# The first bias as a row of the first weight, one rectification per block, row copies on ScalarE

**Trace summary.** One profiled execution on the slowest core, in us unless ns is written; L12 is line 12 of the kernel. 1 busy time (PEld: TensorE's weight loads), 2 busy tenths in 40 slices (PEclk: granted clock), 3 DMA queues, 4 the chain that ended last, 5 costly groups with the idle time before them and its releaser, 6 DMA issues.

```text
span 402.9 us, 9197 instructions
## 1 busy us (share of the span) xinstructions
PE 305.3 (76%) x2602; PEld 282.4 (70%) x2602; DVE 235.5 (58%) x941; ACT 264.6 (66%) x641; POOL 244.7 (61%) x284
## 2 busy tenths in 40 slices
PE   1849989999999992969799967999888788770000
PEld 0639979879997991958799967899877776760000
DVE  4674278989988989588677871252212111211990
ACT  0568579687857875159978734978766666442882
POOL 5376255547556513077776446777777777771784
PEclk9957999999999996899999995999999999895555
DMA  4993000000000000021311001111111112215752
GB/s 114 276 323 86 2 1 2 2 28 26 1 26 26 2 2 27 0 71 55 107 55 47 29 31 50 48 53 55 53 52 50 54 55 52 54 54 174 236 150 78
DMA packets 18201, 26.22 MB, mean 65 GB/s; under 512 B 3952, under 2 KB 9616, under 8 KB 18160
## 3 DMA queue, kind: packets, MB, share of 16 engines
q1 hardware_dynamic: 13616, 16.41, 13.5%
q0 software_dynamic: 4544, 9.32, 7.8%
HBM read 16.86 MB, written 8.85 MB: 64 GB/s over the span
## 4 chain that ended last, share of the span: by engine, by line
PE 40%; DVE 19%; issue 11%; POOL 11%; ACT 8%; DMA 6%; SPq 1%; DVEq 1%; POOLq 0%; ACTq 0%
PE bank L1091 11%; PE bank L1081 11%; PE bank L831 4%; POOL rope_sb L474 4%; POOL y_rows L481 3%; DMA y_rows<-qphi,idx 3%; PE bank L857 3%; PE bank L792 3%; DVE zst L1174 2%; DVE w_sb L1699 2%; POOL rot L405 2%; DVE xn L1190 2%; PE bank L779 1%; ACT xn L653 1%; DVE yst L1174 1%
## 5 line engine op out<-in xcount | busy, mean ns | idle before, releaser
L709 ACT ACTIVATE qphi<-bank,b1T 128x128 f32<-128x128 f32 x284 | 81.6, 372 | 46.0 <-PE bank L1081 45.9
L1091 PE MATMUL bank<-w_sb,qphi 128*128 x568 | 81.1, 285 | 17.7 <-DVE qphi L1533 10.8
L474 POOL DMA_INDIRECT rope_sb<-xn_rows,idx x71 | 69.3, 976 | 36.3 <-issue 18.0
L481 POOL DMA_INDIRECT y_rows<-qphi,idx x71 | 70.9, 999 | 29.7 <-issue 16.8
L1091 PEld LDWEIGHTS bank<-w_sb,qphi 128*128 128x128 f32 x568 | 71.1, 195 | 24.8 <-issue 24.5
L1081 PE MATMUL bank<-qphi,w1c 128*128 128x128 f32 x568 | 78.4, 283 | 1.6 <-ACT w1c L701 0.9
L1081 PEld LDWEIGHTS bank<-qphi,w1c 128*128 128x128 f32 x568 | 71.5, 198 | 2.3 <-issue 1.2
L1533 DVE TENSOR_TENSOR qphi<-bank,b_all 128x128 f32<-128x128 f32 x71 | 20.7, 291 | 87.7 <-DMA y_rows<-qphi,idx 53.1
L701 ACT ACTIVATE w1c<-w_sb 128x512 f32 x71 | 45.8, 647 | 5.4 <-DVE words_i L1519 5.2
L857 PE MATMUL bank<-s_sb,qphi 128*128 128x144 f32 x256 | 35.5, 297 | 0.8 <-DVE att L1243 0.3
L857 PEld LDWEIGHTS bank<-s_sb,qphi 128*128 128x128 f32 x256 | 33.5, 197 | 2.7 <-DVE att L1243 1.2
(11 more groups left out here) (224 smaller groups left out, 561.2 us busy)
## 6 DMA issues: line engine op xcount, KB each, us to landing
w_sb<-in_w SPq DMA_DIRECT2D x1, 2048.0 KB, 11.1
xn_rows<-xn SPq DMA_DIRECT2D x8, 256.0 KB, 2.4
kphi<-y_rows SPq DMA_DIRECT2D x8, 256.0 KB, 3.3
w_sb<-y_rows SPq DMA_DIRECT2D x8, 256.0 KB, 3.9
out<-w_sb SPq DMA_DIRECT2D x8, 256.0 KB, 2.4
rope_sb<-xn_rows,idx POOLq DMA_INDIRECT x71, 2.6
y_rows<-qphi,idx POOLq DMA_INDIRECT x71, 2.3
x_sb<-in_x SPq DMA_DIRECT2D x1, 512.0 KB, 3.6
```

The costliest lines, as they stand in the source:

```text
L474: pool.indirect_dma_start(out=xg[:, k, :], out_offset=None, in_=xn_d[0:N // 2, :] if n < NBA else xn_d, in_offset=bass.IndirectOffsetOnAxi ...
L481: pool.indirect_dma_start(out=y_d, out_offset=bass.IndirectOffsetOnAxis(ap=idx[:, 1, n:n + 1], axis=0), in_=y_sb[:, k, :], in_offset=None) ...
L709: ins = act.activation(hid[:, n % 2, P * c:P * c + P], H_BANK[n % 2][:, P * c:P * c + P], ACT.Relu, bias=b1T[:, :].rearrange("p (x c) -> p ...
L1091: ins = pe.matmul(Y_BANK[n % 2][:, 0:E], hid[:, n % 2, P * c:P * c + P], w2_sb[:, bass.ds(e, 1), c, :].rearrange("p o f -> p (o f)"), star ...
```

**Starting point.**

| what | before |
|---|---|
| time, median of 3 runs (lowest to highest) | 404.74 us (404.56 to 404.76) |
| the profiled execution: its time / its span | 404.64 us / 402.9 us |
| busy share PE, DVE, ACT, POOL | 76%, 58%, 66%, 61% |
| L709 ACT rectification 128x128, x284 | 81.6 us, mean 372 ns |
| L701 ACT copy of the first weight 128x512, x71 | 45.8 us, mean 647 ns |
| L1524 DVE copy of the transposed rows 128x128, x71 | 20.3 us, mean 286 ns |
| L541 ACT exponential of a PSUM bank 128x512, x32 | 18.5 us, mean 598 ns |
| L474, L481 POOL gather and scatter, x71 each | 69.3 and 70.9 us, mean 976 and 999 ns |

**Reference program.**

```python
def _layernorm(x, axis=-1, eps=1e-05):
    m = jnp.mean(x, axis=axis, keepdims=True)
    v = jnp.var(x, axis=axis, keepdims=True)
    return (x - m) / jnp.sqrt(v + eps)
...
    # experts: D=128, H=512, O=128, E=8, TOPK=2; 4096 tokens
    probs = softmax(x_flat @ gate_w.T + gate_b)
    topk_vals, topk_idx = jax.lax.top_k(probs, TOPK)
    dense_gate = zeros.at[rows, topk_idx].set(topk_vals)
    h = jax.nn.relu(jnp.einsum('nd,edh->neh', x_flat, w1) + b1)
    y = jnp.einsum('neh,eho->neo', h, w2) + b2
    out_flat = jnp.einsum('ne,neo->no', dense_gate, y)
...
x = x + _layernorm(attention(_layernorm(x)))
x = x + _layernorm(experts(_layernorm(x)))
```

**Change tried.** The bias of the first product becomes row 127 of each expert's first weight, and entry 127 of each transposed row is 1. The other 127 rows of each weight are loaded and then have the weight's row 127 subtracted from them (the 127 remaining entries of a row sum to minus the entry left out). For that, row 127 is broadcast to all partitions into the space of the second weight, which is loaded after the subtraction. GpSimd does the eight subtractions of 127x512 within the step of chunk 0, in groups of three, two and three. ScalarE rectifies a block in one instruction of 512 columns without a bias, and copies the transposed rows instead of VectorE. The transposition of the biases (TensorE, ScalarE) goes away.

```diff
@@ -148,7 +148,8 @@
 
         w1_sb, w2_sb = sb("w1_sb", [P, NX, HID]), sb("w2_sb", [P, NX, HC, E])
         w1c = sb("w1c", [P, 2, HID])
-        b1_sb, b1T = sb("b1_sb", [NX * HC, P]), sb("b1T", [P, NX * HC])
+        xgT = sb("xgT", [P, XT, E])
+        w1_last = w2_sb[:, :, :, :].rearrange("p x c o -> p x (c o)")
         b2_all = sb("b2_all", [P, NX, E])
 
 
@@ -193,7 +194,6 @@
             return (flat if dt == F32 else flat.bitcast(dt)).rearrange("p (a b) -> p a b", a=a)
 
         xg = rope_sb[:, :, :].rearrange("p a f -> p (a f)").rearrange("p (n e) -> p n e", e=E)
-        xgT = carve(XT, E)
         hid, y_sb = carve(2, HID), carve(UN, E)
         XG_BANK, H_BANK, Y_BANK = (bank[1], bank[0]), bank[4:6], bank[6:8]
         IDX_A, IDX_B = bank[1], bank[2]
@@ -226,7 +226,7 @@
         zsd, ysd = sb("zsd", [P, 2, CH]), sb("ysd", [P, 2, CH])
 
         s = {k: sem(k) for k in (
-            "route_const", "sm_sub", "sm_exp", "masks", "ranked", "hot_ready", "placed", "rank_read", "z_bias", "y_bias", "b1_done", "b1_copied",
+            "route_const", "sm_sub", "sm_exp", "masks", "ranked", "hot_ready", "placed", "rank_read", "z_bias", "y_bias", "w1_shifted", "w1_bias",
             "idx_ready", "eb_ready", "xg_done", "xg_copied", "w1_ready", "h_done", "hid_ready",
             "y_done", "y_ready", "u_done", "f_var", "f_rstd", "f_norm",
             "o_ready", *(f"g_land{i}" for i in range(XR)), *(f"s_land{i}" for i in range(UN)),
@@ -287,11 +287,13 @@
             for dst, src in ((wo_sb[:, :], wo), (sm_sb[:, :], smask), (gw_sb[:, :], gate_w),
                              (gb_sb[:, :], gate_b.to_broadcast([P, NX]))):
                 sp.dma_start(dst, src).then_inc(S.ld_gate, 16)
-            sp.dma_start(b1_sb[:, :], b1.rearrange("e (c m) -> (e c) m", m=P)).then_inc(S.ld_b, 16)
             sp.dma_start(b2_all[:, :, :].rearrange("p x o -> p (x o)"),
                          b2.rearrange("x o -> (x o)").unsqueeze(0).to_broadcast([P, NX * E])).then_inc(S.ld_b, 16)
 
-            sp.dma_start(w1_sb[:, :, :], w1.rearrange("x p f -> p x f")).then_inc(S.ld_w, 16)
+            sp.dma_start(w1_last, w1[:, P - 1, :].unsqueeze(0).to_broadcast([P, NX, HID])).then_inc(S.ld_w, 16)
+            sp.dma_start(w1_sb[0:P - 1, :, :], w1[:, 0:P - 1, :].rearrange("x p f -> p x f")).then_inc(S.ld_w, 16)
+            sp.dma_start(w1_sb[P - 1:P, :, :], b1.unsqueeze(0)).then_inc(S.ld_w, 16)
+            sp.wait_ge(S.w1_shifted, NX)
             sp.dma_start(w2_sb[:, :, :, :], w2.rearrange("x (c p) o -> p x c o", p=P)).then_inc(S.ld_w, 16)
 
             def store(c, h):
@@ -343,6 +345,7 @@
             settle(pool.memset(mhalf[:, :], -0.5))
             pool.memset(s_sb[:, :], 0.0)
             pool.tensor_copy(ident16[:, :], ident[:, :]).then_inc(S.pool_const, 1)
+            pool.memset(xgT[:, :, :], 1.0).then_inc(S.w1_bias, 1)
             pool.memset(rot4[:, :, :, :, SLOTS - 1, :].rearrange("p t a g x -> p (t a g) x"), 0.0)\
                 .then_inc(S.slot_zero, 1)
 
@@ -368,6 +371,13 @@
                                     allow_small_or_imprecise_dtypes=True)
                 ins.then_inc(S.route_const, 1)
 
+            def shift_weights(experts):
+
+                pool.wait_ge(S.ld_w, 48)
+                for e in experts:
+                    pool.tensor_tensor(w1_sb[0:P - 1, e, :], w1_sb[0:P - 1, e, :], w1_last[0:P - 1, e, :],
+                                       ALU.subtract).then_inc(S.w1_shifted, 1)
+
             def power(src, dst, h, have, value, done):
 
                 pool.wait_ge(have, value)
@@ -437,10 +447,14 @@
                     add_rotated(c + 1, 0)
                 if nxt:
                     add_rotated(c + 1, 1)
+                if isinstance(c, int) and c == 0:
+                    shift_weights(range(3))
                 if prev:
                     add_x(c - 1, 1)
                 if nxt:
                     rot_low(c + 1, 0)
+                if isinstance(c, int) and c == 0:
+                    shift_weights(range(3, 5))
                 if prev:
                     power(yvp, yr, 1, S.y_var, 2 * c, S.y_rstd)
                 if nxt:
@@ -455,6 +469,8 @@
                     scale_v(c + 1, 0)
                 if nxt:
                     scale_v(c + 1, 1)
+                if isinstance(c, int) and c == 0:
+                    shift_weights(range(5, NX))
 
             step(-1, False, False, True)
             step(0, False, True, True)
@@ -583,8 +599,6 @@
                     copy_rot(c, 0, 1)
                     features_k(c, 1)
                     copy_rot(c, 1, 1)
-                    if isinstance(c, int) and c == 0:
-                        copy(T_BANK[:, 0:NX * HC], b1T[:, :], S.b1_done, 1, S.b1_copied)
                 if prev:
                     copy(T_BANK[:, :], attT[:, 1, :], S.at_done, 2 * c, S.at_copied)
                 if cur:
@@ -700,31 +714,40 @@
                     act.wait_ge(S.h_done, n - 1)
                 act.activation(w1c[:, n % 2, :], w1_sb[:, bass.ds(here, 1), :].rearrange("p o f -> p (o f)"),
                                ACT.Copy).then_inc(S.w1_ready, 1)
-                of[n] = here
 
             def rectify(n):
 
                 act.wait_ge(S.h_done, n + 1)
-                for c in range(HC):
-                    ins = act.activation(
-                        hid[:, n % 2, P * c:P * c + P], H_BANK[n % 2][:, P * c:P * c + P], ACT.Relu,
-                        bias=b1T[:, :].rearrange("p (x c) -> p x c", c=HC)[:, bass.ds(of[n], 1), c])
-                ins.then_inc(S.hid_ready, 1)
-
-            of, expert = {}, experts_of(act)
-            act.wait_ge(S.ld_w, 32)
+                act.activation(hid[:, n % 2, :], H_BANK[n % 2][:, :], ACT.Relu).then_inc(S.hid_ready, 1)
+
+            def take_rows(n):
+
+                act.wait_ge(S.xg_done, n + 1)
+                act.activation(xgT[0:P - 1, n % XT, :], XG_BANK[n % 2][0:P - 1, 0:E], ACT.Copy)\
+                    .then_inc(S.xg_copied, 1)
+
+            expert = experts_of(act)
+            act.wait_ge(S.ld_w, 64)
+            act.wait_ge(S.w1_shifted, NX)
+            act.wait_ge(S.w1_bias, 1)
             first_weight(0)
             root(zvp, zsd, 0, S.z_var, 2 * NC - 1, S.z_rstd)
             copy(T_BANK[:, :], x2T[:, 1, :], S.x2t_done, 2 * last, S.x2t_copied)
             z_normalise(last, 0, Z_BANK)
+            take_rows(0)
             first_weight(1)
             root(zvp, zsd, 1, S.z_var, 2 * NC, S.z_rstd)
+            take_rows(1)
             for n in range(NB):
                 rectify(n)
                 if n == NBA - 1:
                     first_weight(NBA)
+                    for m in range(NBA, NBA + 3):
+                        take_rows(m)
                 if n + 2 < NB and n + 2 != NBA:
                     first_weight(n + 2)
+                if n + 2 < NB and not NBA <= n + 2 <= NBA + 2:
+                    take_rows(n + 2)
                 if n == 0:
                     z_normalise(last, 1, S_BANK)
                 if n == 1:
@@ -948,8 +971,6 @@
                     if nxt and t == 5:
                         if cur:
                             pe.wait_ge(S.rt_copied, 8 * c + 7)
-                            if isinstance(c, int) and c == 0:
-                                pe.wait_ge(S.b1_copied, 1)
                         x_transposes(c + 1, 0)
                         x_transposes(c + 1, 1)
                         if not cur:
@@ -1109,8 +1130,6 @@
             of, expert = {}, experts_of(pe)
             step(-1, False, False, True)
             pe.wait_ge(S.xt_copied, 2)
-            pe.wait_ge(S.ld_b, 32)
-            pe.transpose(T_BANK[:, 0:NX * HC], b1_sb[:, :], ident[0:NX * HC, 0:NX * HC]).then_inc(S.b1_done, 1)
             pe.wait_ge(S.sorf_ready, 1)
             step(0, False, True, True)
             with pe.Fori(1, NC - 1) as c:
@@ -1122,7 +1141,7 @@
             out_project(last, 1, S_BANK)
             x2_transposes(last - 1, 1)
             pe.wait_ge(S.nu_read, 4 * NC)
-            pe.wait_ge(S.ld_w, 32)
+            pe.wait_ge(S.ld_w, 64)
             of[0] = expert(0)
             for n in range(NBA):
                 block_step(n)
@@ -1518,11 +1537,6 @@
                 link(dve.tensor_reduce(word_f[:, r0:r1], digits[:, r0:r1, :], AX.X, ALU.add))
                 dve.tensor_copy(words_i[:, r0:r1], word_f[:, r0:r1]).then_inc(S.eb_ready, 1)
 
-            def take_rows(n):
-
-                dve.wait_ge(S.xg_done, n + 1)
-                dve.tensor_copy(xgT[:, n % XT, :], XG_BANK[n % 2][:, 0:E]).then_inc(S.xg_copied, 1)
-
             def take_result(n):
 
                 e = expert(n)
@@ -1538,8 +1552,6 @@
 
             def blocks(n):
 
-                if n + 2 < NB:
-                    take_rows(n + 2)
                 if n >= 1:
                     take_result(n - 1)
 
@@ -1600,11 +1612,9 @@
             expert_words(0, NBA, bend_a)
             y_scale(c - 1, 1)
             z_statistics(last, 0)
-            dve.wait_ge(S.ld_b, 32)
```

(5 more changed lines are left out.)

**Predicted.** The prediction took GpSimd's gathers and scatters to bound the expert stage's second 47 blocks, 2.56 us per block. From 404.7 us it took 3 us off for the first blocks and added 1 us for subtractions: 402.7 us, 8 in 10 between 399.8 and 405.8.

**Effect.** The edit cost 16.2% of the run time.

| what | before | after |
|---|---|---|
| time, median (lowest to highest) | 404.75 us (404.56 to 404.87) | 470.97 us (470.04 to 471.24) |
| the profiled execution's span | 402.9 us | 468.8 us |
| ratio, 95% interval | | 1.1622 (1.1605 to 1.1639) |

The change costs 66.2 us.

A forecast was written before the change was run, and what follows sets the result against it.

The forecast's parts named there:

- The loads grow by 2 MB, before anything needs the weights.: Weight loads: 2 MB more to move, finished before any reader needs the weights; no time charged in the sum.
- The eight subtractions on GpSimd were to cost 1 us.: Chunk 0 step: about 10.6 us of subtractions, mostly in idle time; inverse deviations about 3 us late, mostly slack; 1 us charged.
- The shorter work of ScalarE was to return 3 us.: First 24 blocks: shorter rectification minus row copy saves 1.5 to 2 us, less TensorE idling 1 us more; 3 us off.
- The second 47 blocks were to stay as they are.: Expert stage: GpSimd's gathers and scatters set 2.56 us per block, untouched by the change; only the stretch's start could move.

**Why the prediction was wrong.**

The main cause of the 66.2 us is the load of the first weight. To leave row 127 free for the bias, the change loads 127 rows instead of 128, and that load ran at 25 to 26 GB/s with a DMA share of 0.06 to 0.07, about one of 16 engines, up to 109 us. GpSimd's first subtraction, in the middle of the attention's pipeline, waited 52.75 us for it, and from 80 to 110 us no engine worked. With all 128 rows loaded and the bias row written afterwards the kernel took 407.12 us, where the unedited change took 470.64 us on the same chip: 63.5 us by the shape of one load.

The Trainium skill, page "DMA: Bandwidth & Descriptors", section "Why a DMA increments its semaphore by 16 and not by 1", says that a transfer is spread over the largest number of engines, up to 16, that divides the slowest dimension of both of its ends, with 127 partitions on one engine as an example. The traces agree: the share of one sixteenth with 127 rows, no such stretch with 128, nor with 112 and 15.

**"The loads grow by 2 MB, before anything needs the weights."** This is the step that failed. The prediction counted bytes and took the rate for granted, and the change itself made something need the weights early: the subtractions. The kernel before with only its load cut into 127 rows and 1 row took 417.54 us (one execution) beside 417.25 us, and the changed kernel with all 128 rows loaded, which has the same early reader, took 407.12 us. So the slow load and the early reader are both needed.

**The eight subtractions on GpSimd were to cost 1 us.** Their length was well judged, 1.265 us each for a forecast of 1.33 us. With all 128 rows loaded they cost nothing that shows: the inverse deviation of chunk 0 came 2.6 us late, about the 3 us forecast, but the expert numbers were ready at 177.6 us with and without them, at the same clock. The slack was there in full.

**The shorter work of ScalarE was to return 3 us.** This term was wrong too. The sizes held, 0.60 us for the rectification and 0.27 us for a row copy. But the saving was added up from busy time, and at two starts a result is waited for in ScalarE's order: the first row copy stands behind a normalisation, and before the second 47 blocks the next weight stands behind three row copies. With all 128 rows loaded the first product of the first block began 1.84 us later, and it ran with TensorE's clock at its lower level (granted clock 0.50 from 182 to 184 us, where the kernel before has 1.00). Most of that was made up by the second list of indices, which came 0.34 us later; from there to the last scatter the second 47 blocks took 1.3 us longer. This kernel took 407.12 us, 2.3 us above the one before; with the copies put back on VectorE too it took 404.18 us, 0.6 us below it (ratio 0.9978, 0.9958 to 0.9999). So moving the copies cost 2.9 us, and the rest of the change won some 0.6 us, hardly clear of the noise; which part of the rest won it was not tried.

**The second 47 blocks were to stay as they are.** Their period did: in the kernel after, a scatter and a gather still take 0.99 and 0.97 us, each after 0.30 us of issue. Their start was expected to move with the routing alone; the order of ScalarE's work in it was not looked at, and it is there that time was lost.

So the distance of 470.64 us from 404.82 us on that chip, 65.8 us, divides into 63.5 for the load and 2.9 for the copies, less 0.6. These are steps from one kernel to the next, so they add up by themselves. Without the slow load alone the kernel would still have ended above the range of 399.8 to 405.8 us, at 407.12 us.

**What to carry to other kernels.**

When a change alters the shape of a transfer, ask over how many engines it is spread before counting its bytes: here one row less took the load from all engines to one. To free a row of a tile, load the whole tile and write that row afterwards, or cut the load into counts that spread (112 and 15 did). Before work moves to another engine to save busy time, look at the starts of the stages, where the first result is waited for in the order of that engine.

**What the runs showed of the hardware.**

A load on one engine also held back what was queued after it. The rows of SyncE's queue (SPq: start and length of the instruction that issues a DMA) show that the next load, 16 KB, stayed in issue for some 80 us, in the kernel after and in the kernel before with 127 rows and 1 row:

```profile
17.75 80.92 SPq L295 DMA_DIRECT2D w_sb<-in_b  x1
```

```profile
17.12 78.54 SPq L295 DMA_DIRECT2D w_sb<-in_w  x1
```

In the kernel before, the issue of the second weight right behind the load of 128 rows took 0.79 us. With 127 rows and 1 row the second weight was issued only at 96.20 us, and the first store of the rows that the blocks gather at 97.07 us, instead of 80.98 us in the trace of the kernel before, which has the early rise of the clock. What that delay would cost with the early rise was not run.

TensorE's clock can stay at its lower level for some 30 us while TensorE is fully busy. In the kernel before (busy time by stretch, granted clock third from the end) TensorE was busy without a gap from 32 us on, and the clock rose within 34 to 36 us:

```profile
34.00:36.00 2.00, 2.00 (x20) 2.00 (x19) 1.82 (x5) 1.73 (x4) 1.93 (x18) 0.68 0.00 1
36.00:38.00 2.00, 2.00 (x31) 2.00 (x28) 0.00 (x0) 1.74 (x3) 1.37 (x9) 1.00 0.02 4
```

In the kernel after, TensorE was busy without a gap from 32 us on too, but the clock stayed at 0.50 (1.2 GHz) to the stretch from 60 us:

```profile
32.00:34.00 2.00, 2.00 (x22) 2.00 (x20) 1.43 (x11) 1.83 (x4) 1.93 (x3) 0.50 0.09 33
...
40.00:45.00 5.00, 5.00 (x32) 5.00 (x30) 0.00 (x0) 2.11 (x3) 0.00 (x0) 0.50 0.07 25
...
60.00:65.00 5.00, 5.00 (x17) 3.70 (x17) 1.03 (x3) 2.78 (x5) 0.00 (x0) 0.56 0.07 25
```

On one chip the kernel before showed both groups, a median of 404.82 us in 10 executions with a mean granted clock near 0.90 and of 417.88 us in 9 near 0.87. What decides between them was not tried. In the changed kernel it made no difference, as the load ended after either: 471.24 us with the late rise and 470.63 us with the early one.
